# Writing TensorE's loops over pairs of quads out as straight code

### What does this kernel compute?

```python
x = x + cross_attention0(layernorm(x), ctx)                 # 16 heads of 8, softmax      stage L0x
x = x + self_attention(layernorm(x, ln1_w))                 # causal, 16 heads            stage L0s, on r = layernorm(x)
      + moe_mlp(layernorm(., ln2_w))                        # 8 experts, all, top 2 mixed stage L0m
x = x + cross_attention1(layernorm(x), ctx)                 # with relu                   stage L1x
x = x + x' + shared_mlp(x') + routed_experts(x')            # x' = layernorm(x), 16 experts, top 2, capacity: L1a, L1b
x = x + cross_attention2(layernorm(x), ctx)                 #                             stage L2x
x = x + int8_linear(x)                                      # fed to the last stage
x = x + layernorm(masked_attention(layernorm(x), ctx, topk(aw, 32)))  # 8 heads           stage L3
x = x + x @ (W + up @ (lora_up @ (lora_down @ down))).T + b
```

### Which lines change?

A helper `written_out` calls the body of a stage once for each of the 8 quads, with Python numbers for the quad. TensorE's program uses it in the four tiled stages, in L0m and in L1a, and L3 gets a plain Python loop. The order of the matmuls, their operands and their waits stay as they were; no other engine's program is touched.

```diff
+        def written_out(body):
+            for g in range(QUADS):
+                body(g, g % 2, g < QUADS - 1, g > 0)
+
         def each_of_masked(e, body):
...
                 pe.wait_ge(top_step, B * TOP_STEPS + 1)
-                each_of_masked(pe, body)
+                for g in range(QUADS + 2):
+                    body(g, g % 2)
...
                 scores(0, 0, 0, 1)
-                over_parities(pe, body)
+                written_out(body)
                 values(QUADS - 1, 1, U - 1)
...
                     hidden0(0, 0, 0)
-                    over_parities(pe, experts0)
+                    written_out(experts0)
                     continue
...
                     logits(p, 0, nTp(0), rw1, E1)
-                    over_parities(pe, routed)
+                    written_out(routed)
                     continue
```

### What did one profiled run look like?

The page is one execution under the profiler, slowest core; times in us unless marked ns, Lnnn a source line. Parts: engine busy times, 40 slices in busy tenths (PEclk is TensorE's granted clock), DMA queues, the critical chain, the costliest instruction groups (busy, mean ns, idle before and its releaser), DMA issues. The chain is left out here.

```text
span 2006.2 us, 59690 instructions
## 1 busy us (share of the span) xinstructions
PE 1636.4 (82%) x22633; PEld 1141.6 (57%) x22633; DVE 1281.2 (64%) x5688; ACT 747.4 (37%) x1177; POOL 535.8 (27%) x704
## 2 busy tenths in 40 slices
PE   4988958989997999887898766669638889589995
PEld 2666634545555666664666544447416666467774
DVE  2545536876777999983545554559826666658763
ACT  2433422332233666563434321224214334245441
POOL 2111013212100333233221034410245541324433
PEclk9878968988898999996989866779858789789997
DMA  7200000000000000000000000035400000000000
GB/s 213 62 3 3 3 1 2 15 9 8 9 15 11 20 21 20 20 16 28 3 2 3 2 21 27 16 98 150 116 23 24 15 9 3 2 2 8 13 13 17
DMA packets 66745, 52.37 MB, mean 26 GB/s; under 512 B 6603, under 2 KB 59243, under 8 KB 66339
## 3 DMA queue, kind: packets, MB, share of 16 engines
q1 hardware_dynamic: 61219, 41.27, 7.3%
q0 software_dynamic: 4096, 6.86, 1.2%
q10 hardware_dynamic: 1152, 0.39, 0.1%
HBM read 33.26 MB, written 16.78 MB: 25 GB/s over the span
## 5 line engine op out<-in xcount | busy, mean ns | idle before, releaser
L1192 DVE TENSOR_REDUCE nm<-ps 128x8 f32<-128x616 f32 (+1 forms) x256 | 231.0, 902 | 293.7 <-PE ps L1884 286.9
L878 ACT ACTIVATE pt<-ps 77x2048 f32<-77x2048 f32 (+1 forms) x128 | 239.9, 1874 | 277.1 <-PE ps L1906 277.1
L1884 PE MATMUL ps<-arena 32*128 32x308 f32 (+1 forms) x1024 | 248.2, 564 | 46.0 <-DVE nm L1192 26.1
L1903 PE MATMUL ps<-arena 32*77 32x128 f32 (+1 forms) x4096 | 205.8, 320 | 16.8 <-ACT mT L791 16.8
L1485 DVE MATCH_REPLACE8 arena<-top,arena 128x77 f32<-128x77 f32 x1024 | 214.9, 224 | 0.0
L1903 PEld LDWEIGHTS ps<-arena 32*77 32x77 f32 (+1 forms) x4096 | 148.3, 177 | 68.7 <-issue 33.5
L1487 DVE MAX8 top<-arena 128x8 f32<-128x77 f32 x1024 | 156.9, 225 | 0.1
L1208 DVE RECIPROCAL rcd<-ps 128x128 f32<-128x128 f32 x128 | 122.2, 955 | 52.9 <-PE ps L1920 50.6
L1920 PEld LDWEIGHTS ps<-pt,arena 77*32 77x32 f32 (+1 forms) x4096 | 107.9, 113 | 74.7 <-issue 73.7
L1920 PE MATMUL ps<-pt,arena 77*32 77x128 f32 (+1 forms) x4096 | 143.9, 283 | 6.9 <-DVE arena L1212 6.9
L1884 PEld LDWEIGHTS ps<-arena 32*128 32x128 f32 x1024 | 87.6, 208 | 107.2 <-issue 94.6
(11 more groups left out here) (268 smaller groups left out, 3166.1 us busy)
## 6 DMA issues: line engine op xcount, KB each, us to landing
arena<-aw_in SPq DMA_DIRECT2D x32, 308.0 KB, 2.8
to_experts<-zrow SPq DMA_DIRECT2D x1, 5120.0 KB, 26.2
arena<-to_experts SPq DMA_DIRECT2D x16, 320.0 KB, 3.1
of_experts<-arena SPq DMA_DIRECT2D x16, 320.0 KB, 2.7
arena<-ctx_in SPq DMA_DIRECT2D x2, 1232.0 KB
x_out<-x SPq DMA_DIRECT2D x8, 256.0 KB, 2.4
arena<-w_gate_in SPq DMA_DIRECT2D x16, 88.0 KB, 2.1
arena<-w_up_in SPq DMA_DIRECT2D x16, 88.0 KB, 2.1
```

The lines of the kernel that those rows point to most:

```text
L878: act.activation(pt2[0:keys, u % 2, :], ps[0:keys, 0:GROUPS, :].rearrange("k b n -> k (b n)"), ACT.Exp, scale=8.0 ** -0.5).then_inc(exp_do ...
L1192: dve.tensor_reduce(nm[:, u, half * 2 * PER:(half + 1) * 2 * PER].rearrange("q (b h) -> q b h", b=2), ps[:, GROUPS:GROUPS + 2, 0:PER * key ...
L1884: last = pe.matmul(ps[:, GROUPS + b, 0:PER * keys], qt[par][rows(j), u * S:(u + 1) * S], of_keys(par)[rows(j), u].rearrange("c i k -> c (i ...
L1903: pe.matmul(ps[0:keys, j, i * S:(i + 1) * S], of_keys(par)[rows(j), u, i, :], qt[par][rows(j), u * S:(u + 1) * S], start=not own, stop=False)
```

### How fast was the old version?

| | |
|---|---|
| time, median of 3 runs | 2015.66 us (2006.96 to 2015.7) |
| profiled execution | 2008.02 us, span 2006.2 us |
| TensorE matmul (PE) busy | 1636.4 us, 82% |
| TensorE weight loads (PEld) | 1141.6 us, 57% |
| VectorE (DVE) busy | 1281.2 us, 64% |
| ScalarE (ACT) busy | 747.4 us, 37% |
| GpSimd (POOL) busy | 535.8 us, 27% |
| mean granted TensorE clock | 0.864 of full speed |
| instructions in the trace | 59690 |
| instruction queues of the DMA | 3.15 MB and 0.70 MB |

### Did it help?

Faster: a run takes 3.1% less time than it did.

The written-out kernel took 1953.52 us, the median of four runs (1946.05 to 1957.33), against 2015.68 us before (2006.96 to 2018.31, four runs): a ratio of 0.9694, 95% interval 0.9653 to 0.9736, or 62 us less by the medians. The profiled executions lie closer together, 2006.2 us and 1955.5 us of span, 50.7 us apart, since the one of before (2008.02 us) lies near the fastest of its runs and the one of after (1957.33 us) is the slowest of its four. What follows is read in these two.

The account below looks back on a forecast made before the run. TensorE sets the pace in the attention stages. Stops 16 to 24 us, clock 30, L3 about 3, L0m and L1a about 2 sum to 51 to 59 us; 51 off 2015.7 gives 1965 us, range 1928 to 2004.

Parts of the forecast that it names:

- Stops of 3.3 us at eight returns, 26.0 us, all gone: L0x, L1x, L2x, L0s: TensorE stops 3.3 us on average at each loop return, 26.0 us in all; straight code has none.
- Up to 7.5 us lost to the slow clock behind a return, so up to 11 us for each: Behind each attention return, some 15 us at half speed lose about 7.5 us; up to 86 us in eight returns.
- VectorE's and ScalarE's own returns would hold TensorE to about 124 us: First L0x return: TensorE resumes at 121 us, then awaits ScalarE's maxima until about 124 us; 2 to 3 us gained per return.
- Half of the clock's part, 30 us: Eight attention returns: half of the 7.5 us slow-clock loss behind each is counted as gained, 30 us in all.
- an idle time of 2 us that is left: At attention returns: about 2 us idle remains after the change, deciding whether the clock still falls; L0m's 2.42 us showed no fall.
- The single return in L3, the last attention, 3 us: L3: removing TensorE's one loop return gives about 3 us.
- L0m and L1a, the two stages of experts, about 2 us: L0m and L1a, where VectorE is the busier: writing out TensorE's loops gives about 2 us.
- The other side, that the longer program is fetched too slowly: TensorE's straight code: 3 us fetch stops elsewhere, some three more than today at 11 us each, 2048 us; slower 0.06.
- the two parts of the price: Each attention return: the 3.3 us stop plus about 7.5 us lost to the slow clock behind it.
- the wait that was to cut them: At attention returns: TensorE's wait for ScalarE's copy and VectorE's maxima, leaving 2 to 3 us stop gain per return.

### Why was the prediction right in its size and wrong in one step?

In the kernel before, TensorE's hardware loop returned to its head eight times in the four tiled attention stages (L0s, the self attention, and L0x, L1x and L2x, the cross attentions). Each time TensorE stood 2.9 to 3.4 us, 26.0 us in all, and then ran at a granted clock of 0.50 for 6.8 or 17.1 us, 96 us in all (worth some 48 us of full-speed work), where the straight code runs at 1.00. That is the main cause of the 62 us: with stops of 3.6 us put back into the written-out kernel at these eight places, by plain waits, with no jump and with no packet on the instruction queue q8, where each return had one, the time was back at 1.0008 of the kernel before (0.9988 to 1.0028). With small loops put there instead, whose return takes 0.2 us, it stayed at 0.9714. The long return goes with the long way back: TensorE's branches took 3.3 to 3.9 us in loops with 1990 to 2223 instruction records in a pass, and 0.22 to 0.23 us in those of 185 and 746 records.

On this the Trainium skill, in "Runtime: NRT & Kernel Launch", section "Instruction fetch mechanics", says that a taken branch whose target "isn't in the current 2-page window forces a DMA fetch of the target page before execution can continue". The trace agrees on the fetch: one packet of 16 KB moved on the instruction queue q8 within each of TensorE's nine long returns and none within the four short ones. It does not agree on the two pages, if they are of 256 instructions as the same section has them: the loop of 746 records is longer and returned in 0.22 us. That the fetch is what the 3.3 to 3.9 us consist of is not shown; the packet took 0.9 us of the first.

The prediction, point by point:

- **Stops of 3.3 us at eight returns, 26.0 us, all gone.** Right. No such stop is left in the written-out kernel.
- **Up to 7.5 us lost to the slow clock behind a return, so up to 11 us for each.** Right where the slow stretch lasted 17.1 us: the two returns of L0x gave 10.6 and 10.1 us. It lasted 6.8 us in L0s, where they gave 7.5 and 5.3 us, and at the second return of L1x and of L2x, which gave 16.6 and 18.5 us a pair.
- **VectorE's and ScalarE's own returns would hold TensorE to about 124 us, and leave only 2 to 3 us per return, 16 to 24 us in eight.** Wrong; this is the step that failed. ScalarE's returns took at most 0.21 us. VectorE's loop returns once in each of these stages, at other places than TensorE's, and in L0x in 0.28 us; the stops of up to 3.1 us that VectorE shows belong to its long loops in L0s and L0m. At the first return of L0x the written-out TensorE waited 0.44 us for ScalarE and went on at 122.06 us. The stops gave their whole 26 us. The mechanism exists at one other place: VectorE's own return in L0s holds TensorE 3.1 us in both kernels, so it is no part of the gain.
- **Half of the clock's part, 30 us.** The reason given, an idle time of 2 us that is left and lets the clock fall or not, did not exist. The long returns gave more than half: 74 us over nine, of which about 28 us were stops, leaves some 46 us for the clock. In the profiled execution 23 us of this were lost again by lower clocks, nearly all in the first quads of L1x and L2x, so that the net of the clock was 23 us (26 us by the mean granted clock). The 12 us in L1x are chance of the single execution: in a kernel where loops of one pass replaced the straight code, nothing was lost there. The loss in L2x came there too, 6.7 us of it, and whether it belongs to the change is open.
- **The single return in L3, the last attention, 3 us.** Mis-sized: 5.4 us in the trace.
- **L0m and L1a, the two stages of experts, about 2 us.** Nothing: their short loops already returned in 0.22 to 0.23 us.
- **The other side, that the longer program is fetched too slowly.** It did not come: no new stop is put down to issue, and 2.95 MB were fetched on the queue instead of 3.15 MB.

So the places and the two parts of the price were right, and the wait that was to cut them was not there. The forecast of 51 us falls short of the 62 us of the medians because both parts were cut for a wait on the other engines that was not there: 16 to 24 us for stops that gave 26, and the clock by half. That it still came close, and that the spans of the two profiled executions differ by 50.7 us, is luck: the halved 30 us for the clock happen to lie near what was left of its 46 us after losses that the prediction did not name. The range of 1928 to 2004 us held 1953.5 us.

### What carries over to other kernels?

In this kernel a hardware loop's return was cheap where its pass was short and dear where it was long: look in the trace for waits put down to issue once per pass, and read the same place for every engine on its own, since an engine with a short loop returned in 0.2 us beside one that needed 3.5 us. Ask first whether the other engine's loop returns at that place at all. Where TensorE is the one that sets the pace, a stop costs itself and the clock behind it, here 26 us and about as much again or more. Write out the loops whose passes are long; writing out the short ones, in L0m and L1a, moved nothing. VectorE's loop in L0s, whose return still stops TensorE for 3.1 us, would be the next to try; no run here has tried it.

### What was unexpected of the hardware?

- The spread between executions goes with the granted clock: the four of the written-out kernel took 1957.33, 1954.57, 1952.47 and 1946.05 us at mean clocks of 0.874, 0.876, 0.878 and 0.881. The same straight stretch at the start of L1x ran at 0.60 in one trace and at 0.82 in that of the kernel with loops of one pass.
- Eight stops of only 1.05 us, put into the written-out kernel by plain waits, cost 31 us by the spans, with a long fall of the clock at four of the places; eight stops of 3.6 us cost 54 us, with a fall at all eight. Stops of 0.4 to 0.5 us were followed by a fall of 13.7 us at four of the eight places in the slowest of four executions, and yet the median stayed at 0.9714 of the kernel before. The price of a stop of TensorE is not proportional to its length.
- VectorE's loops in L0m (643 records in a pass) and in L0s (446) returned in 2.7 to 3.0 us, while TensorE's of 746 records returned in 0.23 us. VectorE's loops of up to 237 records returned in 0.3 us or less. So the length from which a return is dear is not the same on both engines, counted in records; it lies between 237 and 446 on VectorE and between 746 and 1990 on TensorE, and where was not tried.
